# Two graph-attention layers of three on one core: three stages each turned into one pass with running maxima

**Profile.** How to read it: one execution, slowest core, us unless ns; L and a number is a source line. 1 busy time by engine, 2 the same in 40 slices (tenths; PEclk the granted TensorE clock), 3 DMA queues, 4 the chain that set the end, 5 groups by cost and what they waited for, 6 DMA issues and landing times.

```text
span 3191.0 us, 40052 instructions
## 1 busy us (share of the span) xinstructions
PE 1892.7 (59%) x9531; PEld 1270.1 (40%) x9532; DVE 1625.4 (51%) x2691; ACT 394.9 (12%) x712; POOL 1841.6 (58%) x1786
## 2 busy tenths in 40 slices
PE   3766636555557633655555497788786455555555
PEld 2455524333435433533333343333333333343333
DVE  3389864333333455533333486878787433333348
ACT  0388710000001100000000140000000000000012
POOL 0250018777771350877777307777777877777720
PEclk8888868777778755877777795555555677777765
DMA  1464312333332485233333236555554333333311
GB/s 37 142 180 112 92 34 82 92 91 92 92 92 66 143 226 124 85 91 92 91 91 92 60 102 160 154 155 156 154 151 129 88 91 92 90 92 91 92 56 58
DMA packets 171873, 336.04 MB, mean 105 GB/s; under 512 B 38146, under 2 KB 78395, under 8 KB 171835
## 3 DMA queue, kind: packets, MB, share of 16 engines
q0 software_dynamic: 79872, 218.21, 23.7%
q1 hardware_dynamic: 91963, 117.42, 13.9%
HBM read 318.75 MB, written 16.73 MB: 105 GB/s over the span
## 4 chain that ended last, share of the span: by engine, by line
POOL 51%; issue 21%; DMA 10%; PE 8%; DVE 5%; ACT 4%; SPq 1%; POOLq 1%; DVEq 0%; ACTq 0%
POOL rows L627 40%; POOL query_parts L627 11%; DMA arena<-rows_block_dst 8%; ACT arena L990 2%; ACT arena L991 2%; PE ps L698 1%; PE ps L829 1%; PE ps L873 1%; SPq L470 1%; POOL index_slot L611 1%; PE ps L831 1%; DMA rows<-tab_k,index_slot 1%; DVE arena L1233 1%; PE ps L811 1%; PE ps L690 1%
## 5 line engine op out<-in xcount | busy, mean ns | idle before, releaser
L800 PE MATMUL ps<-arena 128*128 128x265 f32 (+2 forms) x2496 | 887.6, 531 | 755.1 <-DVE arena L1404 743.4
L800 PEld LDWEIGHTS ps<-arena 128*128 128x128 f32 x2496 | 666.8, 275 | 975.9 <-issue 817.9
L627 POOL DMA_INDIRECT rows<-tab_feat,index_slot x448 | 513.6, 1147 | 491.9 <-DVE arena L1400 358.1
L1399 DVE COPY arena<-scores 128x32 f32 (+4 forms) x156 | 30.6, 196 | 1060.5 <-DMA rows<-tab_v,index_slot 375.9
L627 POOL DMA_INDIRECT rows<-tab_v,index_slot x416 | 474.3, 1140 | 123.8 <-issue 118.8
L627 POOL DMA_INDIRECT query_parts<-tab_feat,index_slot x384 | 424.0, 1104 | 113.6 <-issue 109.7
L627 POOL DMA_INDIRECT rows<-tab_k,index_slot x416 | 402.7, 968 | 123.8 <-issue 116.4
L753 PE MATMUL ps<-query_parts,arena 128*128 x1248 | 342.4, 413 | 106.6 <-DVE arena L1318 95.6
L729 PE MATMUL ps<-el_parts,arena 128*128 128x200 bf16 (+1 forms) x2496 | 220.0, 234 | 209.2 <-DVE arena L1233 111.4
L729 PEld LDWEIGHTS ps<-el_parts,arena 128*128 128x128 bf16 x2496 | 158.3, 109 | 225.9 <-issue 83.7
L1400 DVE TENSOR_TENSOR arena<-rows,scores 128x2048 f32<-128x2048 f32 x108 | 246.8, 2285 | 0.0
(11 more groups left out here) (200 smaller groups left out, 1815.5 us busy)
## 6 DMA issues: line engine op xcount, KB each, us to landing
arena<-rows_block_dst SPq DMA_DIRECT2D x156, 256.0 KB
arena<-rows_src_low SPq DMA_DIRECT2D x104, 256.0 KB
arena<-rows_type SPq DMA_DIRECT2D x52, 256.0 KB
rows<-tab_feat,index_slot POOLq DMA_INDIRECT x448
rows<-tab_k,index_slot POOLq DMA_INDIRECT x416
rows<-tab_v,index_slot POOLq DMA_INDIRECT x416
arena<-in_x_t SPq DMA_DIRECT2D x50, 128.0 KB, 2.2
tab_feat<-arena SPq DMA_DIRECT2D x50, 128.0 KB, 1.7
```

Of the source, the lines that this page charges most:

```text
L627: nc.gpsimd.indirect_dma_start(row_slots[s][:, g, :], None, table, bass.IndirectOffsetOnAxis(ap=index_slot[:, s, g:g + 1], axis=0),).then_ ...
L800: nc.tensor.matmul(ps[:, bass.ds(bs[g] & (SUM_BANKS - 1), 1), 0:width].rearrange("p a d -> p (a d)"), onehot[:, s % 2, g, :], weighted[:, ...
```

**Starting point.**

- time before, median of 3: 3187.75 us (3187.66 to 3190.5)
- profiled execution, its own time: 3192.72 us
- its span: 3191.0 us
- mean granted TensorE clock: 0.695 of full speed
- busy: PE / PEld / DVE / ACT / POOL: 1892.7 / 1270.1 / 1625.4 / 394.9 / 1841.6 us
- chain that ended last, by engine: POOL 51%; issue 21%; DMA 10%; PE 8%; DVE 5%; ACT 4%

**Reference program.**

```python
feat = (h @ fc_w.T).reshape(n, heads, out_feats)
el = jnp.sum(feat * attn_l, axis=-1); er = jnp.sum(feat * attn_r, axis=-1)
e = jax.nn.leaky_relu(el[src] + er[dst], 0.2)
m = jax.ops.segment_max(e, dst, num_segments=n)
ex = jnp.exp(e - m[dst])
ssum = jax.ops.segment_sum(ex, dst, num_segments=n)
a = ex / ssum[dst]
rst = jax.ops.segment_sum(feat[src] * a[..., None], dst, num_segments=n)
```

**Patch.** For layers one and two the stages `score`, `soft` and `sum` become one stage `gat`, in which each group of 8 items goes through all steps, with several groups in flight. `el` of a node is stored in its feature row (264 values instead of 256), so the gather brings it. `er[dst]` is still picked on TensorE. The logits of a group are transposed to heads by edges; one scan forwards, which carries on from the group before, and one back give the largest logit of each destination so far; they are transposed back and subtracted. Where a destination continues from the group before and its maximum has grown, the sums in PSUM are multiplied by exp(old - new). The sums keep two PSUM banks, by turns of blocks; ahead of each item's product a matmul of zeros starts either its bank (first item of a block) or a spare one, and ScalarE copies a bank after every item, to a spare place unless the block is done. In all three layers the shares and the row of 0..127 that the one-hot matrix is compared with now lie in PSUM; the third layer's `sum` uses the new zero product and copy as well. New small tables (item codes, segment gaps, group crossings) are made in the first stage. The diff, cut to its core:

```diff
-        tab_feat1 = dram("tab_feat1", (NP, D))
+        tab_feat1 = dram("tab_feat1", (NP, FW))        # FW = D + H1
...
-                            row_slots[s][:, g, :], None, table,
+                            row_slots[s][:, g, 0:FW if n < 2 else D], None, table,
...
 # TensorE
+            def add_items(g, n, onehots, rows_in, width):
+                pe.load(code_regs, sum_code[0:1, bass.ds(item_at(g), GROUP)])
+                codes = [pe.snap(r, min_val=0, max_val=ITEMS * 8 + 7) for r in code_regs]
+                pe.wait_ge(weighted_made, whole(g, n, 1))
+                for i in range(GROUP):
+                    pe.wait_ge(sum_copied, (codes[i] >> 3) + (n * ITEMS + 2))
+                    nc.tensor.matmul(ps[:, SUM_BANK:SUM_BANK + 4][:, bass.ds((codes[i] >> 1) & 3, 1), 0:AW].rearrange(
+                        "p a d -> p (a d)"), no_sums[:, 0:P], no_sums[:], start=True, stop=True)
+                    nc.tensor.matmul(ps[:, SUM_BANK:SUM_BANK + 2][:, bass.ds(codes[i] & 1, 1), 0:width].rearrange(
+                        "p a d -> p (a d)"), onehots[:, i, :], rows_in[:, i, 0:width],
+                        start=False, stop=True, skip_group_check=True).then_inc(sum_mm, 1)
+            def gat(n, name, heads):
...
+                    e, a, b, c = at(0), at(1), at(2), at(3)
+                    if b:
+                        pe.wait_ge(top_made, whole(b, n, 1))
+                        nc.tensor.matmul(flat[:, back + GROUP * heads:back + (GROUP + 1) * heads], first_onehot[0:heads, :],
+                                         change[0:heads, 0:heads], start=True, stop=True)
+                        for i in range(GROUP):
+                            last = nc.tensor.transpose(flat[:, back + i * heads:back + (i + 1) * heads],
+                                                       top[0:heads, z, i * P:(i + 1) * P], ident[0:heads, 0:heads])
+                        last.then_inc(top_back, 1)
+                    if a:
+                        pe.wait_ge(logit_made, whole(a, n, 1))
+                        for i in range(GROUP):
+                            last = nc.tensor.transpose(flat[0:heads, i * P:(i + 1) * P],
+                                                       logit[:, a[1] % 2, i * heads:(i + 1) * heads], ident[:])
+                        last.then_inc(logit_t, 1)
+                    if e:
+                        bs = blocks(item_at(e))
+                        pe.wait_ge(onehot_made[z], half(e, n, 2))
+                        if b:
+                            pe.wait_ge(below_made, whole(b, n, 1))
+                        for i in range(GROUP):
+                            last = nc.tensor.matmul(ps[:, PAIR_BANK, i * 3 * heads:(i + 1) * 3 * heads],
+                                                    dst_onehot[:, z, i * P:(i + 1) * P],
+                                                    er_blocks[:, bass.ds(bs[i], 1), :].rearrange("p a x -> p (a x)"),
                                                     start=True, stop=True)
+                        last.then_inc(er_made, 1)
+                    if c:
+                        add_items(c, n, onehot[:, c[1] % 2], weighted[:, c[1] % 2], width)
...
 # ScalarE
+            def copy_sums(g, n, width):
...
+                for i in range(GROUP):
+                    act.wait_ge(sum_mm, item_at(g, n, i + 1 + CREDIT))
+                    act.wait_ge(sum_copied, item_at(g, n, i + 1))
+                    nc.scalar.copy(acc[:, bass.ds(codes[i] >> 2, 1), 0:width].rearrange("p a d -> p (a d)"),
+                                   ps[:, SUM_BANK:SUM_BANK + 4][:, bass.ds(codes[i] & 3, 1), 0:width].rearrange(
+                                       "p a d -> p (a d)")).then_inc(sum_copied, 1)
+            def gat(n, name, heads):
...
+                    o, b, c = at(0), at(3), at(4)
+                    if b:
+                        act.wait_ge(below_made, whole(b, n, 1))
+                        nc.scalar.activation(ps[:, SHARE_BANK, 0:w], below_top[:, z, 0:w], ACT.Exp)
+                        nc.scalar.activation(rescale[:, z, 0:heads], below_top[:, z, w:w + heads], ACT.Exp)
...
+                    if o:
+                        did(nc.scalar.activation(dst_onehot[:, z], dst_row[:, z], ACT.Square, bias=minus_part_no[:]))
+                        nc.scalar.activation(dst_onehot[:, z], dst_onehot[:, z], ACT.Relu, scale=-1.0,
+                                             bias=ones[:, 0:1]).then_inc(onehot_made[z], 1)
+                    if c:
+                        copy_sums(c, n, width)
...
 # VectorE
+                    a, b, c = at(0), at(1), at(2)
+                    if b:
+                        dve.wait_ge(logit_t, whole(b, n, 1))
+                        dve.wait_ge(gap_in[zb], half(b, n, 1) * 16)
...
+                        then(vec.tensor_tensor_scan(best, gap[:, 0:m], flat[0:heads, 0:m], old, ALU.add, ALU.max))
+                    if a:
+                        dve.wait_ge(er_made, whole(a, n, 1))
...
+                        then(vec.tensor_reduce(terms, ps[:, PAIR_BANK, 0:3 * w].rearrange(
+                            "p (i k h) -> p i h k", i=GROUP, k=3), AX.X, ALU.add))
+                    if b:
...
+                        then(vec.tensor_tensor_scan(best[:, ::-1], gap[:, 1:m + 1][:, ::-1], best[:, ::-1],
+                                                    -BIG, ALU.add, ALU.max))
+                    if a:
+                        dve.wait_ge(gathered[sa], a[0] * (16 * GROUP) + ((uses(n, sa) + 1) * 16 * GROUP))
+                        then(vec.tensor_tensor(terms, terms, row_slots[sa][:, :, D:D + heads], ALU.add))
...
+                        vec.scalar_tensor_tensor(x, x, 0.2, x, ALU.mult, ALU.max).then_inc(logit_made, 1)
...
+                    if c:
+                        dve.wait_ge(exp_made, whole(c, n, 1))
+                        dve.wait_ge(sum_mm, item_at(c, n, CREDIT - GROUP))
+                        share = ps[:, SHARE_BANK, 0:w].rearrange("p (i h) -> p i h", i=GROUP)
+                        vec.tensor_tensor(weighted[:, zc, :, 0:heads * each].rearrange(
+                            "p i (h d) -> p i h d", h=heads)[:, :, :, 0:each - 1],
+                            row_slots[sc][:, :, 0:D].rearrange("p i (h d) -> p i h d", h=heads),
+                            share.unsqueeze(3).broadcast_to([P, GROUP, heads, D // heads]),
+                            ALU.mult).then_inc(slot_used[sc], 1)
+                        vec.tensor_tensor(
+                            onehot[:, zc], ps[:, SHARE_BANK:SHARE_BANK + 1, IOTA_AT:IOTA_AT + P].broadcast_to([P, GROUP, P]),
+                            block_dst[:, bass.ds(item_at(c), GROUP)].unsqueeze(2).broadcast_to([P, GROUP, P]), ALU.is_equal)
+                    if b:
+                        dve.wait_ge(top_back, whole(b, n, 1))
+                        vec.tensor_tensor(below_top[:, zb, 0:w + heads], logit[:, zb, 0:w + heads],
+                                          ps[:, PAIR_BANK, BACK_AT:BACK_AT + w + heads], ALU.subtract).then_inc(below_made, 1)
+                    if c:
+                        dve.wait_ge(sum_copied, item_at(c, n, 2))
+                        dve.load([bank_reg], sum_code[0:1, bass.ds(item_at(c), 1)])
...
+                        vec.tensor_tensor(sums, sums, rescale[:, zc, 0:heads].unsqueeze(2).broadcast_to([P, heads, each]),
+                                          ALU.mult).then_inc(weighted_made, 1)
...
 # VectorE, sums of layer three
-                        iota_free[:, 0:P].unsqueeze(1).broadcast_to([P, GROUP, P]),
+                        ps[:, SHARE_BANK:SHARE_BANK + 1, IOTA_AT:IOTA_AT + P].broadcast_to([P, GROUP, P]),
```

More of the change, by code:

```diff
@@ L23 @@
 I16 = mybir.dt.int16
+U16 = mybir.dt.uint16
 BF16 = mybir.dt.bfloat16
@@ L52 @@
 CREDIT = GROUP + 1
-SUM_BANKS = 8
+TURN = 8
+FW = D + H1
+SCAN_BANKS, PAIR_BANK, SHARE_BANK, SUM_BANK, ZERO_BANK, COPY_BANK = 0, 2, 3, 4, 6, 7
+IOTA_AT = 256
+BACK_AT = 256
 BIG = 1.0e30
@@ L353, in graph_layers, with groups, at, of @@
         HALF = GROUPS // 2
+        LOOPS = GROUPS // TURN - 1
+        flat = ps[:].rearrange("p b x -> p (b x)")
+        def groups(fori, lag, body, chain=None, per=0):
+            def at(t, s, fixed):
+                def of(back):
+                    if fixed:
+                        g = t * TURN + s - back
+                        return (g // TURN, g % TURN) if 0 <= g < GROUPS else None
+                    return t + (s - back) // TURN, (s - back) % TURN
+                return of
+            for s in range(TURN):
+                body(at(0, s, True), True)
+            with fori(0, LOOPS) as t:
+                if chain:
+                    chain.enter(t, TURN * per)
+                for s in range(TURN):
+                    body(at(t + 1, s, False), False)
+                if chain:
+                    chain.leave(LOOPS)
+            for s in range(GROUPS + lag - (LOOPS + 1) * TURN):
+                body(at(LOOPS + 1, s, True), True)
+        def whole(g, n, more=0):
```

(183 more changed lines are left out.)

274 lines of the change are left out of this document (160 added, 114 removed).

**Outcome.** Run time went up by 14.0%.

The changed kernel takes 3635.6 us (3630.0 to 3636.5), against 3187.7 us before: a ratio of 1.140, 95% interval 1.139 to 1.141. It is slower by 448 us.

What follows compares the result with a forecast made beforehand. TensorE and VectorE in turns were to bound the passes, the gathers the third layer's sums: 3187.75 - 358 + 166 - 73 + 25 = 2948 us. Range: 2760 at 10.7 us per group, 3124 at 14.2; faster 0.90, within 0.2% 0.02, slower 0.08.

Steps and rivals of the forecast that it cites:

- The 358 us in which gathers stood still would go: Layers one and two: gathers wait in two waits until score and softmax end; using rows as they come removes 358.1 us.
- A group would take 12.5 us: Group pass of layers one and two: TensorE and VectorE in turns, 1.6 us more than before, 104 groups, 166 us given back.
- VectorE's 10 us: Per group of the pass: two scans at 2.2 us each, row product 2.3, one-hot 1.2, about 2 of small steps and rescaling.
- The strongest way to the other side: Group pass: engine waits and a 0.50 clock stretch a group to 15 us, giving 3208 us; chance of slower 0.08.
- The third layer's sums would stay with the gathers and save 73 us: Third layer's sums: gather-bound, from 10.9 to 9.5 us per group, 52 groups, 73 us saved.
- GpSimd is held up while VectorE works from SBUF alone: Gathers: 1.36 us in a sum stage against 1.19 in the third layer's scores, where VectorE is busier but reads PSUM.
- The forecast of 9.5 us per group: Group pass: gathers alone would allow about 9.5 us per group, against 10.9 before; the pass was not expected to reach it.

**Why the prediction was wrong.**

**The main cause: the matmul of zeros ahead of each item's product has one row. With it an item's two products take 1.51 us of TensorE where they take 1.11 with 128 rows at the same half clock, and TensorE stays at that half clock, 1.2 GHz, through both passes and the last sums.** With 128 rows instead of one, all else the same, the changed kernel takes 3023 us instead of 3636, and its clock in the first pass is 0.75 instead of 0.50. Put alone into the kernel before, one-row zero products cost 252 us (3433 against 3181) and took the clock of a sum stage from 0.74 to 0.50; of 128 rows they cost 8 us (3186 against 3177) at 0.79. So the 448 us lost are more than covered by the 612 us that the one row costs in the changed kernel.

How much of the 612 us is the clock was not measured by itself. An estimate: 0.40 us less per item at an unchanged half clock is 3.2 us per group, some 330 us for the 104 groups of the passes. In the third layer's sums it brings a group from 12.1 to 8.9 us, below the 9.5 us (494 / 52) that a group took there with 128 rows, where the gathers set the pace, so all 127 us won there (621 to 494) need no faster clock. That is about 460 us for the longer items, and leaves about 150 for the clock. The 0.40 us goes with weight loads that are no longer hidden: with one row the zero product's weights were loaded 0.07 us before the product ahead of it ended, with 128 rows 0.65 us before. Whether the clock stays low because of the rows themselves or because of these bare loads is open.

The Trainium skill, "TensorE: Matmul & The Clock Gate", section "What's actually happening", says that the clock is throttled by default, that activity releases it, and that the ratio follows how busy the engine has been. Read by the busy time of the profile, the trace doesn't agree: TensorE was busy for 200 of 200 us in the last sums and stayed at 0.50, while it reached 0.74 when busy for 104 of 200 before. Here the rows of the zero products, changed alone, took the first pass from 0.50 to 0.75.

Point by point:

- *The 358 us in which gathers stood still would go.* The wait at the start went, as foretold: gathers start with the pass. But they then stood still during it, for 380 us in 46 waits for the row product to free a slot, because the passes no longer run at the gathers' pace: layer one took 977 us from first gather to last sum product, against 856 before with its score and softmax stages.
- *A group would take 12.5 us.* It took 18.3 us, and here the forecast failed. Two terms of TensorE's work were mis-sized. The sum product was taken as one record of 0.53 us, but each has two records (2496 for 1248 items) that overlap; in the kernel before it took 0.71 us of busy time on average, and in the changed kernel, at half clock and behind a zero product of one row, 1.18 us, so eight are 9.4 us and not 4.3. The zero products, 0.33 us each there, got no price of their own, and what they would do to the clock and to the product behind them was not thought of. Loading the eight item codes, 2.6 us, was not in the sum at all. VectorE's 10 us stood: with the zero products left out it was busy for 9.4 us per group (234.28 / 25). With the zero products left out the clock was 0.79, a group took 12.0 us and the whole 2851 us, near the forecast, but partly by luck: TensorE and VectorE in turns were to set that pace, with the gathers at 9.5 us per group, while in that run the gathers led at 11.4 us.
- *The strongest way to the other side was a low clock and waits between engines, 15 us per group and 3208 us.* The low clock was right, and priced too low for the same reason. Waits in turns were no large part: VectorE's longest waits were for TensorE's transposes, 746.8 us in 102 waits, and these stood in order behind the slow products.
- *The third layer's sums would stay with the gathers and save 73 us.* They became TensorE's: 8 x (1.17 + 0.33) = 12 us per group, busy all the time, and 54 us were lost. With zero products of 128 rows they went back to the gathers and took 494 us against 566 before: 72 us saved, so this term was right but for the one row.
- *GpSimd is held up while VectorE works from SBUF alone.* Borne out by the two traces: with the shares and the compared row in PSUM, a gather of the third layer's sums took 969 ns on average instead of 1140. The Trainium skill, "GPSIMD Engine Reference", section "Specifications", says that GpSimd's SBUF interfaces are shared with VectorE and contended by instructions with two SBUF inputs; the trace agrees. It gained nothing in the kernel as changed, as the gathers had left the critical path. In the passes the gathers were still held up: with the zero products left out a gather took 1.09 us on average, and one that began 0.2 us after the backward scan, which reads SBUF alone, took 3.01 us instead of 0.95. The forecast of 9.5 us per group had not counted that scan.
- *Not foreseen:* 2.6 us per group in which TensorE stands idle ahead of the first zero product of a pass. It is the load of eight item codes into registers, which could begin only after the picks were released. With that load at the head of the turn the idle time was 0.3 us and the kernel took 3411 us: 225 us, the second cost of the change. How much the two repairs bring together was not tried.

**What to carry to other kernels.**

Divide an engine's busy time with an operation by the number of times it is called, rather than using the mean of its records as its price, and read an engine's clock with its work: a product priced at a stretch of 0.74 may have to be paid at 0.50. A helper matmul of one row between full ones can cost far more than its own time (zeros here; one row of bias or of a broadcast was not tried), so give it all rows where the result allows, and look at the granted clock and at the weight loads in that stretch. Load registers that steer a group ahead of the semaphore wait, while the engine still has queued work.

**What the runs showed of the hardware.**

A TensorE that the profile shows as never resting can stay at 1.2 GHz: 200 us busy of 200 at 0.50, with zero products of one row between products of 128 rows. With zero products of 128 rows the stretches shown ran at 0.75 to 0.84, and an item went from 1.11 to 0.56 us within a group. The zero products hold nothing but zeros in both cases, so it isn't their data. A product of one row is not needed for a low clock: the third layer's scores of the kernel before, with products of 128 and 64 rows, ran at 0.50 while TensorE was busy for 163 of 200 us.

A product of one row can lengthen the product behind it at the same clock: at 0.50 the f32 product of 128 x 128 by 265 columns took 1.18 us in the chain of waits behind a zero product of one row, and 0.89 behind one of 128 rows.

A VectorE scan with both inputs in SBUF can hold a gather. In the run with 128-row zero products the timeline has a gather that takes 3.24 us instead of 0.95, begun with the backward scan, while the forward scan, which reads PSUM, let one pass at 0.95:

```profile
510.66 2.33 DVE L1449 TENSOR_TENSOR_SCAN arena<-arena,ps 8x1024 f32<-8x1024 bf16 x1
510.83 0.95 POOL L718 DMA_INDIRECT query_parts<-tab_feat,index_slot  x1 [0.30 <-issue]
...
513.33 3.24 POOL L718 DMA_INDIRECT query_parts<-tab_feat,index_slot  x1 [0.30 <-issue]
513.36 2.27 DVE L1460 TENSOR_TENSOR_SCAN arena<-arena 8x1024 f32<-8x1024 bf16 x1
```
